# The shared expert of a mixture-of-experts layer, spread over attention, routing and join

## What was changed

The first product of batches 0 and 1 goes into turn 7 of the attention, behind that turn's product of probabilities and values, and that of batches 2 and 3 into turn 8, behind the logits; the relu of these four goes there as well. `route` keeps the first product of batches 4 and 5 ahead of the ranks and of 6 and 7 behind them, and the second product of batches 0 to 4. The second product of batches 5 to 7 is done by TensorE in the join's block into three PSUM banks, and VectorE adds each ahead of its adds for batches 0, 1 and 2. The hidden activations of the shared expert are placed at the end of the buffer, so those of batches 5 to 7 outlive the join's loads; the join's three planes go to three places that are free by then.

```diff
+def shared_h(pe, m, b, bank):
+    _, h_full, h_ready = m["shared"]
+    w = ffn1_buffers(m)
+    if b >= 2:
+        pe.wait_ge(h_ready, b - 1)
+    for i in range(KD):
+        for k in range(KD):
+            ins = pe.matmul(bank[:, i * S:(i + 1) * S], w["sw1"][:, k, i * P:(i + 1) * P],
+                            w["x3T"][:, k, b * S:(b + 1) * S], start=(k == 0), stop=(k == KD - 1))
+    ins.then_inc(h_full, 1)
+def shared_y(pe, m, b, bank):
+    shT, sw2, b2, cwT, y_full, _ = m["shared_y"]
+    for q in range(QT):
+        y = bank[:, q * D:(q + 1) * D]
+        for k in range(KD):
+            pe.matmul(y, shT[:, b, k, q * P:(q + 1) * P], sw2[:, k, :], start=(k == 0), stop=False)
+        ins = pe.matmul(y, cwT[:, QT * b + q, :], b2, start=False, stop=True)
+    ins.then_inc(y_full, 1)
+def shared_relu(act, m, b, bank):
+    shT, h_full, h_ready = m["shared"]
+    act.wait_ge(h_full, b + 1)
+    for i in range(KD):
+        ins = act.activation(shT[:, b, i, :], bank[:, i * S:(i + 1) * S], ACT.Relu, bias=ffn1_buffers(m)["sb1"][:, i:i + 1])
+    ins.then_inc(h_ready, 1)
...
 def route(nc, a, m, which):
...
-                for b in range(4):
-                    shared_h(pe, b)
+                for b in (4, 5):
+                    shared_h(pe, m, b, ps[2 + b % 2])
             pe_ranks(pe, r, m, nth, *last, ranks)
...
-                for b in range(4, B):
-                    shared_h(pe, b)
+                for b in (6, 7):
+                    shared_h(pe, m, b, ps[2 + b % 2])
                 pe.wait_ge(r["slots_ready"], nth + 1)
...
-                for b in range(B):
+                for b in range(EARLY_Y):
                     pe.wait_ge(cwT_ready, b // 2 + 1)
                     if b >= 2:
                         pe.wait_ge(y_added, b - 1)
...
+                    shared_y(pe, m, b, ps[2 + b % 2])
...
+EARLY_Y = 5
...
 def cross1(nc, a, m):
...
+    cv.at = m["shared_at"] = m["W1WORDS"] - 1400 - B * KD * S
+    m["shared"] = cv.take(P, B, KD, S), m["sem"]("s1_h_full"), m["sem"]("s1_h_ready")
...
+        if b >= B - 1:
+            if b == B - 1:
+                pe.wait_ge(w_in, 48)
+                pe.wait_ge(kvq_act, 3 * B)
+            for i in range(2):
+                shared_h(pe, m, 2 * (b - B + 1) + i, (kq_ps, xy_ps)[i])
...
+        if b >= B - 1:
+            act.wait_ge(w_in, 48)
+            for i in range(2):
+                shared_relu(act, m, 2 * (b - B + 1) + i, (kq_ps, xy_ps)[i])
...
 def join1(nc, a, m, out):
-    got = Carve(m["w2"], m["W1WORDS"]).take(P, TOP1, NT, D)
+    y_full, y_added = m["shared_y"][4:]
+    after = Carve(m["w2"], m["W1WORDS"])
+    after.at = m["shared_y_at"]
+    got = (ffn1_buffers(m)["x3T"].rearrange("p k (t d) -> p (k t) d", d=D), after.take(P, NT, D),
+           Carve(m["r"], m["RW"]).take(P, NT, D))
...
+        @block.tensor
+        def _(pe):
+            for b in range(EARLY_Y, B):
+                shared_y(pe, m, b, m["psum"][b])
...
             for b in range(B):
+                if b + EARLY_Y < B:
+                    late = b + EARLY_Y
+                    dve.wait_ge(y_full, late + 1)
+                    dve.tensor_tensor(tile2(x, late), tile2(x, late), m["psum"][late][:, :], ALU.add).then_inc(y_added, 1)
+                if b >= EARLY_Y:
+                    dve.wait_ge(y_added, b + 1)
                 dve.wait_ge(row_in[b][0], row_in[b][1] + 16 * TOP1)
```

More of the change, by code:

```diff
@@ L1252, in route @@
         sw1, sw2, sb1, x3T, cs = w["sw1"], w["sw2"], w["sb1"], w["x3T"], w["carve"]
[L1253 to L1256, removed]
-        ps, x = m["psum"], m["x"]
[L1259 to L1266, removed]
+        shT, h_full, h_ready = m["shared"]
+        b2, cwT = cs.take(E1 + 1, D), cs.take(E1 + 1, NT, P)
+        assert cs.at <= m["shared_at"]
+        m["shared_y_at"] = cs.at
+        cw_full, cwT_ready, y_full, y_added, b2_in = (m["sem"]("s1_" + t) for t in (
+            "cw_full", "cwT_ready", "y_full", "y_added", "b2_in"))
+        ps, x = m["psum"], m["x"]
+        m["shared_y"] = shT, sw2, b2, cwT, y_full, y_added
     with nc.Block(no_gpsimd_drain=True) as block:
@@ L1338, in _ @@
                 act_exp(act, r, nth, last[1] - last[0])
[L1339 to L1344, removed]
+                for b in range(4, B):
+                    shared_relu(act, m, b, ps[2 + b % 2])
                 for j in range(4):
@@ L1709, in cross1 @@
     sw1, sw2, sb1, x3T, cv = w["sw1"], w["sw2"], w["sb1"], w["x3T"], w["carve"]
+    at = cv.at
+    cv.at = m["shared_at"] = m["W1WORDS"] - 1400 - B * KD * S
+    m["shared"] = cv.take(P, B, KD, S), m["sem"]("s1_h_full"), m["sem"]("s1_h_ready")
+    cv.at, cv.words = at, m["shared_at"]
     got = Carve(m["r"], m["RW"]).take(P, NT, D)
@@ L1949, in join1 @@
 def join1(nc, a, m, out):
-    got = Carve(m["w2"], m["W1WORDS"]).take(P, TOP1, NT, D)
+    y_full, y_added = m["shared_y"][4:]
[3 more added lines that the diff above has]
+           Carve(m["r"], m["RW"]).take(P, NT, D))
+    assert after.at <= m["shared_at"] + EARLY_Y * KD * S
     sem = m["sem"]
@@ L1961, in rows @@
         ts = slice(b * QT, (b + 1) * QT)
-        eng.dma_start(got[:, k, ts, :], planes[k, :, ts, :]).then_inc(row_in[b][0], 16)
+        eng.dma_start(got[k][:, ts, :], planes[k, :, ts, :]).then_inc(row_in[b][0], 16)
     with nc.Block(no_gpsimd_drain=True) as block:
@@ L1989, in _ @@
                         dve.wait_ge(joined, TOP1 * b + k)
-                    dve.tensor_tensor(tile2(x, b), tile2(x, b), got[:, k, b * QT:(b + 1) * QT, :]
+                    dve.tensor_tensor(tile2(x, b), tile2(x, b), got[k][:, b * QT:(b + 1) * QT, :]
                                       .rearrange("p t d -> p (t d)"), ALU.add).then_inc(joined, 1)
```

## The program it belongs to

```python
x = x + _L1_xattn_ref(_layernorm(x), ctx_768, ...)
x = x + _L1_ffn_ref(_layernorm(x), ...)

def _L1_ffn_ref(x, router_W, router_b, sW1, sb1, sW2, sb2, eW1, eb1, eW2, eb2):
    shared = relu(xt @ sW1 + sb1) @ sW2 + sb2          # 2048 x 256 @ 256 x 256, twice
    probs = softmax(xt @ router_W + router_b)
    top_p, top_i = top_k(probs, 3)
    cw = zeros((n, 15)).at[arange(n)[:, None], top_i].set(top_p)
    h = relu(einsum('nd,edh->neh', xt, eW1) + eb1)
    routed = einsum('ned,ne->nd', einsum('neh,ehd->ned', h, eW2) + eb2, cw)
    return shared + routed
```

## Where the time went without the edit

| what | value |
|---|---|
| time, median of 3 runs | 1099.58 us (1098.41 to 1102.31) |
| time of the profiled execution | 1097.86 us |
| its span | 1096.1 us |
| TensorE matmul busy over the span | 938.4 us (86%) |
| VectorE busy | 569.0 us (52%) |
| GpSimd busy | 344.8 us (31%) |
| mean granted TensorE clock | 0.92 of 2.4 GHz |
| `route` for layer 1, from its first TensorE matmul to its last VectorE add | 873.0 to 920.2 us |
| join, from its first row load to its last add | 1070.5 to 1093.2 us |

### One profiled run, no edit

The page is one execution under the profiler, slowest core; times in us unless marked ns, Lnnn a source line. Parts: engine busy times, 40 slices in busy tenths (PEclk is TensorE's granted clock), DMA queues, the critical chain, the costliest instruction groups (busy, mean ns, idle before and its releaser), DMA issues. The chain is left out here.

```text
span 1096.1 us, 23438 instructions
## 1 busy us (share of the span) xinstructions
PE 938.4 (86%) x7994; PEld 796.3 (73%) x7995; DVE 569.0 (52%) x1668; ACT 447.9 (41%) x1008; POOL 344.8 (31%) x368
## 2 busy tenths in 40 slices
PE   7999999967889868888837999997999597999990
PEld 5677777756778768877737999995788474888870
DVE  2655556655778876888730000001578541555555
ACT  2545445532777756777602111111444130333320
POOL 3122111001344554455840111111126650344440
PEclk9999999989898888889758999997999798999995
DMA  7098999105243552345119654513343221344428
GB/s 231 9 329 291 415 424 424 84 5 124 89 123 88 136 141 60 87 136 140 52 36 329 210 177 168 185 58 111 124 160 136 88 87 39 118 124 132 125 96 311
DMA packets 80099, 169.93 MB, mean 155 GB/s; under 512 B 10385, under 2 KB 55714, under 8 KB 73858
## 3 DMA queue, kind: packets, MB, share of 16 engines
q1 hardware_dynamic: 63616, 91.05, 27.1%
q0 software_dynamic: 13632, 73.37, 17.4%
q10 hardware_dynamic: 2754, 4.22, 1.1%
HBM read 83.72 MB, written 84.89 MB: 154 GB/s over the span
## 5 line engine op out<-in xcount | busy, mean ns | idle before, releaser
L1533 POOL DMA_INDIRECT ys<-r_all,to x85 | 81.5, 959 | 268.9 <-DVE r_all L1496 160.3
L1455 PE MATMUL bank<-w_all,r_all 128*128 x616 | 146.9, 380 | 0.0
L913 ACT ACTIVATE r_all<-bank,r_all 128x256 f32<-128x256 f32 x256 | 108.9, 482 | 63.9 <-DVE r_all L964 62.5
L1455 PEld LDWEIGHTS bank<-w_all,r_all 128*128 128x128 f32 x616 | 110.6, 190 | 12.1 <-issue 0.4
L804 PE MATMUL bank<-ident,r_all 128*128 128x128 f32 x512 | 90.5, 305 | 4.3 <-issue 4.3
L1496 DVE COPY r_all<-bank 128x256 f32<-128x256 f32 x23 | 9.8, 425 | 162.1 <-PE bank L1455 162.1
L964 DVE TENSOR_REDUCE r_all<-bank 128x2 f32<-128x512 f32 x128 | 86.1, 680 | 10.7 <-PE bank L794 10.2
L1421 PE MATMUL bank<-r_all,w_all 128*128 128x128 f32 x736 | 87.4, 278 | 4.8 <-DMA w_all<-in_w 4.8
L1421 PEld LDWEIGHTS bank<-r_all,w_all 128*128 128x128 f32 x736 | 85.4, 194 | 5.2 <-issue 5.1
L970 POOL TENSOR_TENSOR r_all<-r_all 128x512 f16<-128x512 f32 x64 | 75.7, 1184 | 40.9 <-ACT r_all L920 40.8
L920 ACT COPY r_all<-bank 128x512 f32<-128x512 f32 x128 | 76.0, 594 | 23.0 <-PE bank L804 22.6
(11 more groups left out here) (198 smaller groups left out, 1780.1 us busy)
## 6 DMA issues: line engine op xcount, KB each, us to landing
zs<-z_all POOLq DMA_DIRECT2D x15, 2304.0 KB, 21.7
w_all<-in_w SPq DMA_DIRECT2D x31, 1024.0 KB, 5.0
zs<-z_all POOLq DMA_DIRECT2D x8, 2112.0 KB, 17.3
r_all<-zs SPq DMA_DIRECT2D x62, 144.0 KB, 2.1
w_all<-in_ew SPq DMA_DIRECT2D x12, 640.0 KB, 5.2
w_all<-k_parts SPq DMA_DIRECT2D x16, 384.0 KB, 4.7
q_parts<-w_all SPq DMA_DIRECT2D x24, 128.0 KB, 2.4
k_parts<-w_all SPq DMA_DIRECT2D x8, 384.0 KB, 2.6
```

Source lines behind the costliest of these rows:

```text
L913: ins = act.activation(p[:, h % 2, q, :], s_ps[h % 2][:, q * S:(q + 1) * S], ACT.Exp, bias=nmax[:, h % 2, q:q + 1])
L1455: ins = pe.matmul(y_ps[p][:, 0:D], hT[:, p, i, :], w2[:, bass.ds(e * (MK * D) + i * D, D)], start=(i == 0), stop=(i == MK - 1))
L1533: pool.indirect_dma_start(ys, bass.IndirectOffsetOnAxis(m["to"][:, j:j + 1], 0), y[:, u, :], None).then_inc(y_out[u], 16)
```

## Expected

TensorE was taken to bound the routing block, whose end moves from 920.2 to 901.5 us (-18.7); the join gives back 3.7. The sum is -15 us, forecast 1084.6 us, range 1080.5 to 1089.

## Timing with the edit

New time over old: 0.9928, so faster.

| kernel | median (range) | against the kernel before, 95% interval |
|---|---|---|
| before | 1099.58 us (1098.41 to 1102.31) | |
| changed | 1092.77 us (1091.03 to 1093.90) | 0.9928 (0.9913 to 0.9944) |

The change makes the kernel 6.8 us faster. The profiled execution of the changed kernel took 1093.47 us, with a span of 1091.7 us; before it was 1096.1 us. Over the span TensorE is busy 948.8 us (87%, before 938.4), VectorE 569.2 us (52%) and GpSimd 344.9 us (32%); the mean granted clock is 0.918.

A forecast was written before the change was run, and what follows sets the result against it.

The forecast's parts named there:

- the large term: Routing block: ends at 901.5 us instead of 920.2, 18.7 us less, with five second products of 3.37 us each.
- the cost of the three late products in the join: Join: clock down at opening (0.52), back after 6 us of work; VectorE's last 18 adds begin 3.7 us later.
- a full clock throughout: Join: with the clock never down, the last 18 adds would begin only 0.7 us later, not 3.7.
- its way to the other side: Lower clock in routing block (2 us saved) and join (11 us lost), about 1108 us; slower kernel given 0.02.
- the clock in the attention's last turns: Attention: two first products (1.79 us each) fill most of TensorE's 859.1-864.6 us hole, clock stays up; two more fit behind logits.

## Looking back

### Why the prediction was wrong

The forecast was 15 us faster, 1084.6 us (1080.5 to 1089); it came out 6.8 us faster, 1092.77 us. The direction and the large term held; one term of the sum was mis-sized, and one that had been put at nothing was 1 to 2 us.

In what follows, first and second products are those of the shared expert, batch by batch. The change moves four first products out of the routing block into the attention ahead of it, and the second products of batches 5 to 7, the late products, into the join at the end.

**The step that failed: the cost of the three late products in the join.** It was put at 3.7 us, from a clock that is down when the join opens and comes back after 6 us of work, as it had in the routing block of the kernel before. The clock did not come back at all. It stayed at 0.50 for all 19 us in which TensorE worked through the three batches, a batch took 6.3 us in place of the 3.37 of the full clock, and the join grew by 9.4 us, from 22.7 to 32.1. This is the main cause of the measured outcome: the routing block got 19.6 us shorter and the join took 9.4 of them back. The forecast promised 8.2 us too much, and 5.7 of them are this term. With eight extra products that kept TensorE busy across the 3.85 us hole before the join, the clock stayed at 1.00, the join took 23.2 us and the kernel 1083.76 us, 17.0 us less than the kernel before, timed beside it. The forecast had priced a full clock throughout at 0.7 us in the join, 18.0 us less in all.

The recovery time was carried over from other work: in the routing block the clock came back under first products, which use all 128 rows back to back, while a late product has, for each 128 tokens, two 128-row products, then a 16-row one with the gate weights, and the weight load pauses 0.65 us between the two kinds. With the 16-row product replaced by a 128-row one the clock came back after about 3 us in the same join, in the one execution taken (1081.24 us); whether the 16-row products or the pauses kept it down is not shown. The same mix held the full clock for 17 us in the routing block, where it was entered at full clock: in both places it stayed at the level at which it was entered. The warning was there to be used: the forecast named a clock that stays down as its way to the other side, with 11 us lost in the join, but gave it only together with a low clock in the routing block, about 1108 us, and gave a slower kernel 2%. With that price for the join alone the forecast's sum is -18.7 + 11 = -7.7 us, 1091.9 us, outside its range and 0.9 us from what was measured; part of that closeness is luck, as smaller terms were off both ways.

The Trainium skill, in TensorE: Matmul & The Clock Gate, under What's actually happening, has it that "the default state is throttled, and activity releases the throttle." With 128-row products alone the trace agrees (0.50, then 0.97 and 1.00); in the changed kernel's join it does not, with TensorE's matmuls busy for all of 1059 to 1076 us at 0.50, and there the measurement decides.

**What was right: the routing block.** It was to end 18.7 us earlier relative to its start and ended 19.6 earlier. The ranks no longer wait for first products (VectorE's 6.12 us wait is gone), and the five remaining second products take 3.37 us each. How much belongs to which part was seen with all second products back in the routing block: the kernel took 1094.34 us, the routing block 38.1 us. So moving four first products into the attention is worth 9 to 9.5 us of the block, and moving three second products out another 10.2, of which the join takes all but 0.7 back. By these lengths the first products bring nearly all of the gain; the two medians, 1092.77 and 1094.34 us, cannot be told apart.

**A second step that failed, smaller: the clock in the attention's last turns.** The first products of batches 0 and 1 were to fill most of TensorE's idle stretch there, so that the clock stays up, and those of batches 2 and 3 were to fit behind the logits before the routing block opens, at no cost. The clock fell all the same in all four traces with the change. The second pair took 5.4 to 5.9 us in place of 3.6, and the relus behind it are what the block's opening waits for. The trace with all second products in routing shows it, in its timeline and in one window (PEclk is the third figure from the end):

```profile
860.56 3.62 PE L1240 MATMUL bank<-w_all 128*128 128x256 f32 x16
...
866.21 0.66 PE L1757 MATMUL bank<-ident,w_all 128*128 128x128 f32 x4 [2.04 <-DVE w_all L137]
...
869.60 5.73 PE L1240 MATMUL bank<-w_all 128*128 128x256 f32 x16
...
875.36 0.84 ACT L1261 ACTIVATE w_all<-bank,w_all 128x256 f32<-128x256 f32 x2 [1.07 <-PE bank L1240]
...
876.51 0.34 SPq L1299 DMA_DIRECT2D w_all<-in_b  x1
```

```profile
868.00:872.00 4.00, 4.00 (x16) 3.55 (x15) 0.95 (x5) 0.00 (x0) 3.08 (x4) 0.50 0.30 113
```

The last relu ends at 876.2 us, and the routing block opens 0.3 us later. From the last row maximum of the attention on, the changed kernel's three variants need 21.1 to 21.3 us to that point and the two traces of before 19.2 and 19.3: 2 us that the sum did not have. In the profiled execution of the changed kernel it was 0.9.

**Not foreseen: the two profiled executions are 4.6 us apart before the added work begins.** At the last row maximum of the attention the changed kernel is at 858.4 us and the kernel before at 853.8; a second trace of the kernel before is there at 856.1, and three further traces with the change at 854.6 to 856.4. So at least half of the 4.6 us is the spread of executions, and the spans (-4.4 us) understate the change. From that point to the end the changed kernel is 9.0 us shorter. The medians say 6.8; the 2 us between the two lie ahead of that point or in the spread, and no run here settles it.

### What to carry to other kernels

Work moved off a busy block into one where TensorE was idle has to be priced at the clock that this work gets there, and the time in which the clock recovers is not to be taken from a stretch with other products: here 3.7 us were forecast and 9.4 paid. Look at what TensorE does in the microseconds before the moved work starts: behind a hole of 3.85 us this work ran at half speed to its end, and 3.6 us of useless products in that hole made the kernel 9 us faster. When two stages change against each other, read their lengths one by one, since here 19.6 and 9.4 us net to a small total, and take a second trace of the old kernel before giving a shift of 2 or 3 us a cause.

### What the runs showed of the hardware

- TensorE's granted clock stayed at 0.50 over 19 us in which its matmuls were busy throughout (128-row and 16-row products in turn, 0.65 us pauses of the weight load between them), and the same products held 1.00 when they started at 1.00 (10 us in the join, 17 us in the routing block).
- With 128-row products alone in their place (18 products, 36 records) the clock rose after about 3 us (0.50, then 0.97), while the DMA engines moved 320 GB/s, in one execution. Loads at up to 397 GB/s did not lower a clock of 1.00.
- Between 128-row and 16-row products the weight load pauses 0.65 us at half clock, and 0.33 us at the full clock (in the routing block of the changed kernel):

```profile
889.47 0.29 PEld L1252 LDWEIGHTS bank<-w_all 16*128 16x128 f32 x2 [0.33 <-issue]
890.09 0.73 PEld L1251 LDWEIGHTS bank<-w_all 128*128 128x128 f32 x4 [0.33 <-issue]
```

- TensorE's clock fell in the attention although two batches of first products (3.62 us at the full clock) had left only 2.04 us of its idle stretch: 1.00 from 864 to 866 us, 0.72 from 866 to 868, then 0.50 to 872 (trace with all second products in the routing block).
- Two executions of one kernel were 2.3 us apart after 855 us of the same program, and the mean clock of their earlier windows differed (0.84 and 0.79 from 500 to 550 us).
